# Loading the scan's input two steps ahead, and a direction's weights once per direction

## The chip, the cores and the metric

The kernel runs on all 8 cores of one Trainium2 chip. Each core takes 2 of the 16 images and works alone. The metric is device time in microseconds (us) of the slowest core; lower is better. The engines of a core are TensorE (PE in the profile, its weight loads PEld), VectorE (DVE), ScalarE (ACT), GpSimd (POOL) and SyncE (SP), which here only issues DMAs and waits. "q" behind an engine marks its queue of DMA issues.

## The reference

For an input x of [16, 128, 64, 64], float32:

```python
h = conv1x1(x, fc1_w, fc1_b)                    # 128 -> 256 channels
h = silu(depthwise3x3(h, dw_w) + dw_b)
xi, z = split(conv1x1(h, in_proj_w, in_proj_b)) # 2 x 256 channels
xi = silu(xi)
y = ss2d_core(xi, x_proj_w, dt_proj_w, dt_proj_b, A_log, Ds)
y = layernorm_c(y) * silu(z)
y = layernorm_c(conv1x1(y, out_proj_w, out_proj_b))
return conv1x1(y, fc2_w, fc2_b) + x             # 256 -> 128 channels
```

`ss2d_core` is a selective scan over the 4096 pixels of an image in two directions k (forward, and backward), with 16 states for each of 256 channels:

```python
dt, B, C = split(x_proj_w[k] @ xs)              # 16, 16 and 16 rows
dt = softplus(dt_proj_w[k] @ dt + dt_proj_b[k])
h  = h * exp(dt * A) + (dt * x) * B             # token after token, per state
y  = sum over states of h * C, + Ds * x         # the two directions are added
```

## The kernel before

**Tiling.** The 256 channels are two halves of 128 partitions. A window is 512 tokens; an image has 8 windows, and a step is one window in one direction. Steps 0 to 7 are image 0 forward, 8 to 15 image 0 backward, 16 to 23 image 1 forward, 24 to 31 image 1 backward. `Step` (L108) holds what a step does beside its scan. Each step goes through 16 states, n = 0 to 15 ("slots").

**The scan of a state.** ScalarE writes the decay exp(dt * A) (L1025); VectorE multiplies dt * x by the row of B (L1327) and scans, once for each half (L1334); GpSimd multiplies h by the row of C (L1446); TensorE adds the product, transposed, into a bank of sums (L600). Some states are swapped: GpSimd makes the product with B ahead (L1433), and ScalarE puts the decay where VectorE's product would stand (L1045). Rows of B and C come in pairs of states, broadcast by ScalarE's DMA queue from a scratch in HBM (L993); the pair of states 2m and 2m+1 is issued at slot 2m - 4.

**Beside the scan of step s**, the next step's dt is prepared: `low_ranks` (L634, TensorE, slot 1) multiplies xi of step s+1 by `low_w`; ScalarE copies the ranks (L977, slot 2); `dt_proj` (L644, slots 3 and 4) and ScalarE's L1007 and L1008 follow; the softplus stands at slot 5, and GpSimd makes dt and dt * x at slots 8 to 11. `low_ranks` writes `pre_bank`, and so waits for ScalarE's `silu_xi` (L939, slot 0) where a unit of the first part has just used that bank. Each engine runs its program in order.

**Parts around it.** The first part (the convolutions and projections up to xi and z) runs in units of 256 tokens, up to two in a step (`UNITS`); units of image 0 fill xi in place for steps 0 to 7, later ones are stored to a scratch in HBM and loaded by window. From step `DIRECT` = 8 on, xi comes by `load_window`. In the backward direction ScalarE also makes the skip term from xi of its own step (L1211, slot 4). The last part takes a window two steps after its backward scan: post1 (first norm, gating) and post2 (output projection, second norm, fc2). post2 stands in steps 10 to 17 and 26 to 31; its result is ready at slot 12 (`finish_out`, L1065), and then SyncE stores it.

**SyncE's order in step s** (the list that the change touches, L560 to 580) is: `load_window(s + 1)`, `load_z`, `load_x`, the halo rows of the next unit (`pre_in`), the stores of finished units (`pre_out`), and in post2 steps `store_out`, which waits for the result. SyncE is not in step with the other engines; it stands at whatever wait comes next. `load_window(s1)` waits for the skip, for the stored xi, for dt * x of step s1 - 2, and for the positive part of dt of step s1 - 1 (`s_lin`), and then issues four DMAs on one semaphore: xi (L518), `low_w` (L503), `dt_w` (L504) and `dt_b` (L505). `low_ranks` waits for all four. xi has two buffers, used by turns; `low_w`, `dt_w` and `dt_b` have one each.

Of the kernel before, what the change touches and what calls it, by code (L numbers as in the profile page):

```python
# [30 lines left out]
IMAGES = BATCH // CORES  # L31
P = 128
INNER, STATES, RANK, DIRS = 256, 16, 16, 2
HALVES = INNER // P
# [3 lines left out]
WINS = TOKENS // WIN  # L38
BLOCKS = WIN // P
HALF = WIN // 2  # L40
PRES = TOKENS // HALF
ROWS = HALF // W
STEPS = DIRS * WINS
# [19 lines left out]
DIRECT = WINS  # L63
# [76 lines left out]
def walk(do_step):  # L140

    for b in range(IMAGES):
        for k in range(DIRS):
            for w in range(WINS):
                do_step(Step(b, k, w))
# [6 lines left out]

def xi_in_count(s):

    return 48 if s < DIRECT else 48 + 64 * (s - DIRECT + 1)


def halo_count(q, par):
# [80 lines left out]
def wait(engine, sem, value):  # L239

    if value > 0:
        engine.wait_ge(sem, value)  # L242


def build(nc, d):

    ctx = ExitStack()
    with ctx:
        def sb(name, shape, dt=F32):
            return ctx.enter_context(nc.sbuf_tensor(name, shape, dt))  # L250
# [4 lines left out]
        def sem(name):  # L255
            return ctx.enter_context(nc.semaphore(name))
# [41 lines left out]
        xi = [sb(f"xi{i}", [P, HALVES, WIN]) for i in range(2)]  # L298
# [49 lines left out]
        def xi_at(q):  # L348

            if is_direct(q):  # L350
                return xi[q // 2 % 2][:, :, q % 2 * HALF:(q % 2 + 1) * HALF]
            return xi_out[:, :, :]

        def z_at(q):

            if q in (1, 3):
                return gated[:, :, q // 2 * HALF:(q // 2 + 1) * HALF]
            return o_t[:, :, 0:HALF] if q == 2 else z_out[:, :, :]
# [18 lines left out]
        s_xi_in = sem("xi_window_loaded")  # L377
        s_z_in = sem("z_window_loaded")
        s_x_in = sem("x_window_loaded")
        s_xi_st = sem("xi_stored")  # L380
# [20 lines left out]
        s_low = sem("low_ranks_ready")  # L401
        s_lowr = sem("low_rows_copied")
        s_dtp = sem("dt_projected")
        s_lin = sem("dt_positive_part_ready")
# [4 lines left out]
        s_dtx = sem("dtx_ready")  # L409
# [56 lines left out]
        @block.sync  # L466
        def _(sp):
            for where, what in first_constants:
                sp.dma_start(where, what).then_inc(s_first, 16)

            def load_pre(q, b, hw, par):

                top, bottom = hw == 0, hw == PRES - 1
                inner = x_halo[par][:, :, 1:W + 1]
                if top:
                    pieces = [(0, 1, None), (1, ROWS + 2, 0)]
                elif bottom:
                    pieces = [(ROWS + 1, ROWS + 2, None), (0, ROWS + 1, hw * ROWS - 1)]
                else:
                    pieces = [(0, 2, hw * ROWS - 1), (2, ROWS + 2, hw * ROWS + 1)]  # L480
                src = [d["zero_row"].rearrange("p (r w) -> p r w", r=1) if row is None
                       else d["x"][b, :, row:row + hi - lo, :] for lo, hi, row in pieces]

                wait(sp, s_conv, q - 1)
                if q == 0:

                    sp.wait_ge(s_cleared, 2)
                for (lo, hi, _), rows in zip(pieces, src):
                    sp.dma_start(inner[:, lo:hi, :], rows).then_inc(s_halo[par], 16)

            def store_pre(q, b, hw):

                tok = slice(hw * HALF, (hw + 1) * HALF)
                xi_to, z_to = xi_dram[b, :, :, tok], z_dram[b, :, :, tok]

                wait(sp, s_xia, q + 1)
                sp.dma_start(xi_to, xi_at(q)).then_inc(s_xi_st, 16)
                wait(sp, s_za, q + 1)
                sp.dma_start(z_to, z_at(q)).then_inc(s_z_st, 16)

            def load_directions_weights(k):

                sp.dma_start(low_w[:, :, :], d["low_w"][k].rearrange("(a p) n -> p a n", p=P)).then_inc(s_xi_in, 16)  # L503
                sp.dma_start(dt_w[:, :], d["dt_w_t"][k]).then_inc(s_xi_in, 16)  # L504
                sp.dma_start(dt_b[:, :], d["dt_b"][k]).then_inc(s_xi_in, 16)  # L505

            def load_window(s1, b, k, win, par, skips=0):

                src = xi_dram[b, :, :, win * WIN:(win + 1) * WIN]
                stored = 16 * (b * PRES + 2 * win + 2)  # L510


                wait(sp, s_skip, skips)
                wait(sp, s_xi_st, stored)
                wait(sp, s_dtx, 2 * (s1 - 1))
                wait(sp, s_low, s1 - 1)
                wait(sp, s_lin, 2 * s1)
                sp.dma_start(xi[par][:, :, :], src).then_inc(s_xi_in, 16)  # L518
                load_directions_weights(k)

            def load_z(p, b, win):

                src = z_dram[b, :, :, win * WIN:(win + 1) * WIN]
                stored = 16 * (b * PRES + 2 * win + 2)

                wait(sp, s_gz, 2 * p)
                wait(sp, s_z_st, stored)
                sp.dma_start(z_in[:, :, :], src).then_inc(s_z_in, 16)

            def load_x(p, b, win):  # L530

                src = x_flat[b, :, win * WIN:(win + 1) * WIN]

                wait(sp, s_fc2, p)
                sp.dma_start(x_in[:, :], src).then_inc(s_x_in, 16)

            def store_out(p, b, win):

                to = out_flat[b, :, win * WIN:(win + 1) * WIN]
                wait(sp, s_res, p + 1)  # L540
                sp.dma_start(to, result[:, :]).then_inc(s_out_st, 16)

            def pre_in(q):
                load_pre(q, q // PRES, q % PRES, q % 2)

            def pre_out(q):
                store_pre(q, q // PRES, q % PRES)


            pre_in(0)  # L550
            for where, what in constants:
                sp.dma_start(where, what).then_inc(s_const, 16)
            pre_in(1)
            load_directions_weights(0)
            for q in range(AHEAD):
                if q + 2 <= AHEAD:
                    pre_in(q + 2)
                pre_out(q)

            def step(st):  # L560

                b, k, w, s = st.b, st.k, st.w, st.s
                skips = b * WINS + k * w
                if not st.last and s + 1 >= DIRECT:
                    k1, w1 = divmod((s + 1) % STEPS, WINS)
                    load_window(s + 1, (s + 1) // STEPS, k1, w1 if k1 == 0 else WINS - 1 - w1, (s + 1) % 2, skips)
                if st.post1:
                    load_z(st.p1, st.p1 // WINS, st.p1_window)
                if st.post2:
                    load_x(st.p2, st.p2 // WINS, WINS - 1 - st.p2 % WINS)  # L570
                if st.late is not None:
                    pre_in(st.late)
                if st.finish is not None:
                    pre_out(st.finish)
                if st.early is not None:
                    pre_out(st.early)
                    if UNITS[s + 1][0] is not None:
                        pre_in(UNITS[s + 1][0])
                if st.post2:
                    store_out(st.p2, st.p2 // WINS, WINS - 1 - st.p2 % WINS)  # L580

            walk(step)
            end = IMAGES * WINS
            load_z(end - 1, IMAGES - 1, 0)
            for p in (end - 2, end - 1):
                load_x(p, IMAGES - 1, end - 1 - p)
            for p in (end - 2, end - 1):
                store_out(p, IMAGES - 1, end - 1 - p)
            sp.wait_ge(s_xi_st, 16 * IMAGES * PRES)
            sp.wait_ge(s_z_st, 16 * IMAGES * PRES)  # L590
            sp.wait_ge(s_out_st, 16 * end)
# [3 lines left out]
        def _(pe):  # L595
# [31 lines left out]
            def low_ranks(s1, par):  # L627


                pe.wait_ge(s_xi_in, xi_in_count(s1))  # L630
                if s1 < DIRECT:
                    pe.wait_ge(s_xia, 2 * s1 + 2)
                for c in range(HALVES):
                    last = mm(pre_bank[0:LOW, :], low_w[:, c, :], xi[par][:, c, :], start=(c == 0), stop=(c == HALVES - 1))  # L634
                last.then_inc(s_low, 1)
# [285 lines left out]
        def _(act):  # L921
# [219 lines left out]
            def step(st):  # L1141

                s, par, nxt = st.s, st.parity, 1 - st.parity
                for n in range(STATES):
# [62 lines left out]
                    if n == 4 and st.k == 1:  # L1207
                        wait(act, s_skip_y, st.b * WINS + st.w)
                        act.wait_ge(s_xi_in, xi_in_count(s))
                        for a in range(HALVES):  # L1210
                            last = run(skip[:, a, :], xi[par][:, a, :], ACT.Copy, scale=D_sum[:, a:a + 1])  # L1211
                        last.then_inc(s_skip, 1)
# [333 lines left out]
```

## Time and profile before

| | us |
|---|---|
| median of 3 runs | 1863.85 (1861.37 to 1871.79) |
| the profiled execution, its own time | 1861.65 |
| its span on the slowest core (core 2) | 1859.9 |
| spans of the eight cores | 1849.0 to 1859.9 |

| engine | busy us | share of the span |
|---|---|---|
| DVE | 1724.8 | 93% |
| POOL | 1640.9 | 88% |
| PE | 1421.1 | 76% |
| ACT | 1350.7 | 73% |

The span runs from the first instruction to the last of a core; the time has some 1.8 us more around it. The scan is laid out state after state; a step takes 52 to 60 us, a state of the plain kind 3.5 us of VectorE. Rows give the start in us from the span's start; in brackets stands the idle time of the engine just before the instruction, and what ended it. Times of one core are not those of another: each has its own zero.

### The profile page before, as it was taken

The numbers are of one execution on the slowest core, as the hardware profiler recorded it, in microseconds if no ns is written. First come the engines' busy times: TensorE is split into PE (matmuls) and PEld (weight loads), VectorE is DVE, ScalarE is ACT, GpSimd is POOL, SyncE is SP. The second block draws the span as 40 slices with busy tenths as digits, with TensorE's granted clock in tenths as the row PEclk, the third lists the DMA queues.
The fourth block names the chain that finished last, engine by engine and source line by source line (L and its number), as shares of the span: only waits on it lengthen the run. The fifth ranks groups of instructions, "written<-read, shape, count | busy, mean of one in ns | idle before, by whom it ended". The sixth has DMA issues, their size and how long they took to land. (4 is left out here: it accounts for less than half of the span.)

```text
span 1859.9 us, 22886 instructions; the slowest of 8 cores (1849.0 to 1859.9 us)
## 1 busy us (share of the span) xinstructions
PE 1421.1 (76%) x7012; PEld 1077.6 (58%) x7012; DVE 1724.8 (93%) x1968; ACT 1350.7 (73%) x2500; POOL 1640.9 (88%) x830
## 2 busy tenths in 40 slices
PE   5899998887778877787877777866666776776665
PEld 4687776675566655565655655644444554554553
DVE  1779999999999989999999999999999999999991
ACT  2777788887677788887878767675555678777763
POOL 0388999999999999998999999999999999999982
PEclk9988889998788899998989888776656687887786
DMA  3654555566564565655656455554455445564431
GB/s 85 204 155 186 180 187 185 167 193 208 192 202 169 170 207 162 208 184 174 211 188 199 165 186 205 187 184 172 164 177 199 157 169 195 189 202 175 169 129 34
DMA packets 111646, 328.90 MB, mean 177 GB/s; under 512 B 44982, under 2 KB 62608, under 8 KB 78756
## 3 DMA queue, kind: packets, MB, share of 16 engines
q10 hardware_dynamic: 38912, 270.55, 42.2%
q1 hardware_dynamic: 72612, 56.90, 10.7%
q8 instruction: 55, 0.90, 0.2%
q14 instruction: 67, 0.55, 0.1%
HBM read 304.35 MB, written 23.07 MB: 176 GB/s over the span
## 5 line engine op out<-in xcount | busy, mean ns | idle before, releaser
L1446 POOL TENSOR_TENSOR hc<-h,bc_rows 128x1024 f32<-128x1024 f32 x512 | 1203.7, 2365 | 163.1 <-DVE h L1334 138.4
L1334 DVE TENSOR_TENSOR_SCAN h<-decay,carry,u_bank 128x512 f32<-128x512 f32 x726 | 886.4, 1263 | 3.6 <-ACT carry L1039 3.6
L600 PE MATMUL y_bank<-ident,hc 128*128 128x128 f32 x4096 | 663.5, 318 | 245.0 <-POOL hc L1446 216.3
L600 PEld LDWEIGHTS y_bank<-ident,hc 128*128 128x128 f32 x4096 | 560.4, 165 | 414.7 <-POOL hc L1446 314.6
L1025 ACT ACTIVATE decay<-dt,A 128x512 f32<-128x512 f32 x836 | 554.0, 715 | 114.7 <-DVE h L1334 88.1
L1327 DVE TENSOR_TENSOR u_bank<-dtx_bank,bc_rows 128x512 f32<-128x512 f32 x836 | 531.4, 681 | 1.7 <-ACT dtx_bank L999 1.7
L1334 DVE TENSOR_TENSOR_SCAN h<-u_bank,carry,decay 128x512 f32<-128x512 f32 x170 | 207.6, 1263 | 22.2 <-issue 15.2
L1433 POOL TENSOR_TENSOR decay<-dtx,bc_rows 128x1024 f32<-128x1024 f32 x94 | 222.6, 2368 | 2.3 <-DMA bc_rows<-bc_scratch 2.3
L1045 ACT ACTIVATE u_bank<-dt,A 128x512 f32<-128x512 f32 x188 | 128.0, 688 | 90.6 <-DVE h L1334 89.9
L610 PE MATMUL post_bank<-x_halo,conv_w 128*128 128x256 f32 x504 | 136.4, 422 | 14.4 <-ACT xi L939 11.4
L1334 DVE TENSOR_TENSOR_SCAN h<-decay,u_bank 128x512 f32<-128x512 f32 x110 | 127.7, 1202 | 11.6 <-ACT carry L1039 11.1
L610 PE MATMUL pre_bank<-x_halo,conv_w 128*128 128x256 f32 x504 | 128.3, 397 | 2.4 <-DMA x_halo<-in_x 2.4
L634 PE MATMUL pre_bank<-xi,low_w 128*48 128x512 f32 x128 | 84.1, 794 | 56.3 <-DMA dt_b<-in_dt_b 31.0
L610 PEld LDWEIGHTS post_bank<-x_halo,conv_w 128*128 128x128 f32 x504 | 102.9, 214 | 30.2 <-issue 15.7
L610 PEld LDWEIGHTS pre_bank<-x_halo,conv_w 128*128 128x128 f32 x504 | 96.1, 202 | 15.5 <-DMA x_halo<-in_x 3.5
L644 PE MATMUL pre_bank<-low_rows,dt_w 16*128 16x512 f32 x126 | 86.7, 773 | 4.0 <-ACT dt_lin L1008 4.0
L1007 ACT ACTIVATE dt_exp<-pre_bank,dt_b 128x512 f32<-128x512 f32 x63 | 43.4, 689 | 57.8 <-PE pre_bank L644 57.6
L1428 POOL TENSOR_TENSOR dtx<-dt,xi 128x512 f32<-128x512 f32 x62 | 79.4, 1281 | 0.0
L1418 POOL TENSOR_TENSOR dt<-dt_exp,dt_lin 128x512 f32<-128x512 f32 x62 | 79.3, 1278 | 0.0
L600 PE MATMUL post_bank<-ident,o 128*128 128x128 f32 x116 | 27.2, 380 | 59.5 <-ACT o L1118 57.8
L634 PEld LDWEIGHTS pre_bank<-xi,low_w 128*48 128x48 f32 x128 | 16.5, 153 | 95.0 <-issue 57.2
L697 PE MATMUL post_bank<-out_w,gated 128*128 128x256 f32 x232 | 65.1, 409 | 4.5 <-ACT o L1082 4.3
(163 smaller groups left out, 1529.5 us busy)
## 6 DMA issues: line engine op xcount, KB each, us to landing
bc_rows<-bc_scratch ACTq DMA_DIRECT2D x256, 1024.0 KB, 5.2
xi<-xi_scratch SPq DMA_DIRECT2D x24, 512.0 KB, 6.1
z_in<-z_scratch SPq DMA_DIRECT2D x16, 512.0 KB, 6.1
z_scratch<-z_out SPq DMA_DIRECT2D x29, 256.0 KB, 6.0
xi_scratch<-xi SPq DMA_DIRECT2D x16, 256.0 KB, 3.0
xi_scratch<-xi_out SPq DMA_DIRECT2D x16, 256.0 KB, 5.9
x_in<-in_x SPq DMA_DIRECT2D x16, 256.0 KB, 6.7
out<-result SPq DMA_DIRECT2D x16, 256.0 KB, 2.1
```

The source lines that it names most:

```text
L600: return mm(out, in_, ident[:, :], is_transpose=True, start=start, stop=True, skip_group_check=True)
L610: last = mm(out, conv_w[:, tap, a * P:(a + 1) * P], x_halo[par][:, dy:dy + ROWS, dx:dx + W], start=(tap == 0), stop=False)
L634: last = mm(pre_bank[0:LOW, :], low_w[:, c, :], xi[par][:, c, :], start=(c == 0), stop=(c == HALVES - 1))
L644: mm(pre_bank[:, :], dt_w[:, a * P:(a + 1) * P], low_rows[0:RANK, :], start=True, stop=True).then_inc(s_dtp, 1)
L1025: last = run(decay[:, n % RING, a, :], dt[s % 2][:, a, :], ACT.Exp, scale=A[:, s // WINS % DIRS, a, n:n + 1])
L1045: run(u_bank[a][:, :], dt[s % 2][:, a, :], ACT.Exp, scale=A[:, s // WINS % DIRS, a, n:n + 1]).then_inc(s_sdecay, 1)
L1327: V.tensor_tensor(u_bank[a][:, :], dtx_bank[a][:, :], bc_rows[:, n % C_RING, 0, :], ALU.mult).then_inc(done, 1)
L1334: V.tensor_tensor_scan(h[:, n % RING, a, way], rows[0], rows[1], 0.0 if st.fresh else carry[:, n, a:a + 1], ALU.mult, ALU.add).then_inc(do ...
L1418: G.tensor_tensor(dt[par][:, a, :], dt_exp[:, a, :], dt_lin[:, a, :], ALU.add).then_inc(s_dt, 1)
L1428: G.tensor_tensor(dtx[:, a, :], dt[par][:, a, :], xi[par][:, a, :], ALU.mult).then_inc(s_dtx, 1)
L1433: G.tensor_tensor(decay[:, n % RING, :, :], dtx[:, :, :], bc_rows[:, n % C_RING, 0, :].rearrange("p (a n) -> p a n", a=1).broadcast_to((P, ...
L1446: G.tensor_tensor(hc[:, n % RING, :, :], h[:, n % RING, :, :], bc_rows[:, n % C_RING, 1, :].rearrange("p (a n) -> p a n", a=1).broadcast_t ...
```

## The change

`load_window` is called for step s + 2 in step s, behind the other loads and the stores of units and ahead of `store_out`. Its skip count is that of step s. It waits for dt * x of step s1 - 1, for the ranks of step s1 - 1, and only where s1 is the first step of a direction (8, 16 and 24) for the positive part of step s1 - 1 (`HALVES * s1`); there the direction's weights are loaded, ahead of xi. The first direction's weights are loaded in the setup, as before. The count of the semaphore is changed to match.

```diff
 def xi_in_count(s):
 
-    return 48 if s < DIRECT else 48 + 64 * (s - DIRECT + 1)
+    return 48 * (s // WINS + 1) + 16 * max(s - DIRECT + 1, 0)
@@
-            def load_window(s1, b, k, win, par, skips=0):
+            def load_window(s1, b, k, win, skips):
 
                 src = xi_dram[b, :, :, win * WIN:(win + 1) * WIN]
-                stored = 16 * (b * PRES + 2 * win + 2)
-
-
                 wait(sp, s_skip, skips)
-                wait(sp, s_xi_st, stored)
-                wait(sp, s_dtx, 2 * (s1 - 1))
-                wait(sp, s_low, s1 - 1)
-                wait(sp, s_lin, 2 * s1)
-                sp.dma_start(xi[par][:, :, :], src).then_inc(s_xi_in, 16)
-                load_directions_weights(k)
+                wait(sp, s_xi_st, 16 * (b * PRES + 2 * win + 2))
+                wait(sp, s_dtx, HALVES * (s1 - 1))
+                wait(sp, s_low, s1)
+                if s1 % WINS == 0:
+                    wait(sp, s_lin, HALVES * s1)
+                    load_directions_weights(k)
+                sp.dma_start(xi[s1 % 2][:, :, :], src).then_inc(s_xi_in, 16)
@@
                 b, k, w, s = st.b, st.k, st.w, st.s
-                skips = b * WINS + k * w
-                if not st.last and s + 1 >= DIRECT:
-                    k1, w1 = divmod((s + 1) % STEPS, WINS)
-                    load_window(s + 1, (s + 1) // STEPS, k1, w1 if k1 == 0 else WINS - 1 - w1, (s + 1) % 2, skips)
                 if st.post1:
@@
                     if UNITS[s + 1][0] is not None:
                         pre_in(UNITS[s + 1][0])
+                s2 = s + 2
+                if DIRECT <= s2 < IMAGES * STEPS:
+                    b2, k2, w2 = s2 // STEPS, s2 // WINS % DIRS, s2 % WINS
+                    load_window(s2, b2, k2, w2 if k2 == 0 else WINS - 1 - w2, b * WINS + k * (w + 1))
                 if st.post2:
                     store_out(st.p2, st.p2 // WINS, WINS - 1 - st.p2 % WINS)
```

## Rows read from the trace of the kernel before

**Rows 1.** The page, busy us (share of the span) and instructions of each engine.
```profile
PE 1421.1 (76%) x7012; PEld 1077.6 (58%) x7012; DVE 1724.8 (93%) x1968; ACT 1350.7 (73%) x2500; POOL 1640.9 (88%) x830
```

**Rows 2.** Waits of core 2: who waited for whom, us in all, times, longest.
```profile
PE pre_bank L634 <- DMA dt_b<-in_dt_b: 31.0, 10, 6.8
```

**Rows 3.** Timeline of SyncE's issues, steps 10 and 11 on core 2: start, us, what.
```profile
656.49 0.37 SPq L541 DMA_DIRECT2D out<-result  x1
657.03 1.71 SPq L518 DMA_DIRECT2D xi<-xi_scratch  x1
...
660.77 1.19 SPq L505 DMA_DIRECT2D dt_b<-in_dt_b  x1
675.87 0.56 SPq L528 DMA_DIRECT2D z_in<-z_scratch  x1
```

**Rows 4.** Timeline of all engines, step 11 on core 2.
```profile
665.26 0.84 ACT L939 ACTIVATE xi_out<-pre_bank,in_b 128x256 f32<-128x256 f32 x2
...
670.10 3.40 PE L634 MATMUL pre_bank<-xi,low_w 128*48 128x512 f32 x4 [6.83 <-DMA dt_b<-in_dt_b]
...
673.54 0.58 ACT L977 COPY low_rows<-pre_bank 48x512 f32<-48x512 f32 x1 [3.98 <-PE pre_bank L634]
...
680.47 1.30 ACT L1045 ACTIVATE u_bank<-dt,A 128x512 f32<-128x512 f32 x2
...
681.35 2.46 DVE L1334 TENSOR_TENSOR_SCAN h<-u_bank,carry,decay 128x512 f32<-128x512 f32 x2 [3.29 <-POOL decay L1433]
...
683.32 1.35 ACT L1211 ACTIVATE skip<-xi,D_sum 128x512 f32<-128x512 f32 x2
```

**Rows 5.** Timeline of step 11 on core 3: the projection, and VectorE's scan of state 4.
```profile
667.11 3.08 PE L634 MATMUL pre_bank<-xi,low_w 128*48 128x512 f32 x4 [2.43 <-DMA dt_b<-in_dt_b]
...
678.49 2.46 DVE L1334 TENSOR_TENSOR_SCAN h<-u_bank,carry,decay 128x512 f32<-128x512 f32 x2
```

**Rows 6.** Step 28 on core 2: stretch, its us, then PE, PEld, DVE, ACT, POOL busy, clock, DMA.
```profile
1597.50:1652.00 54.50, 39.42 (x194) 28.25 (x194) 54.39 (x62) 43.45 (x101) 51.84 (x29) 0.78 0.55 188
```

**Rows 7.** Steps 11 to 17: stretch, its us, DVE busy, clock, DMA; cores 2, 3, 4, 6, 7.
```profile
665.00:1069.10 404.10, 380.44 (x460) 0.92 0.57 188
665.40:1057.80 392.40, 380.20 (x459) 0.92 0.60 193
658.60:1063.70 405.10, 380.50 (x459) 0.91 0.57 188
...
657.70:1057.40 399.70, 380.43 (x460) 0.89 0.58 189
658.20:1062.80 404.60, 380.25 (x460) 0.89 0.59 188
```

**Rows 8.** Spans and mean granted clock of two cores.
```profile
core 2: 1859.9 us, clock 0.826
core 3: 1851.0 us, clock 0.827
```

**Rows 9.** Step 1 on core 3, then on core 0: stretch, DVE busy, clock, DMA.
```profile
126.40:182.80 56.40, 53.27 (x60) 0.81 0.53 180
...
122.20:175.20 53.00, 53.00 (x59) 0.94 0.57 186
```

**Rows 10.** Steps 10 and 12 on core 2, columns as in rows 6.
```profile
607.30:665.00 57.70, 48.28 (x248) 36.95 (x248) 54.95 (x67) 47.62 (x95) 53.53 (x30) 0.88 0.56 170
...
724.70:780.60 55.90, 43.28 (x248) 32.31 (x248) 54.83 (x68) 48.29 (x97) 53.18 (x29) 1.00 0.62 192
```

**Rows 11.** Loads of bc_rows issued from 600 to 1120 us on core 2.
```profile
DMA to landing us min/median/max: 4.3/5.8/10.7
```

**Rows 12.** Timeline of step 11, core 2: ScalarE's issue at slot 4, GpSimd's make-ahead after slot 5.
```profile
679.39 0.34 ACTq L993 DMA_DIRECT2D bc_rows<-bc_scratch  x1
...
689.75 2.38 POOL L1433 TENSOR_TENSOR decay<-dtx,bc_rows 128x1024 f32<-128x1024 f32 x1
```

**Rows 13.** The page's group of GpSimd's make-aheads: busy, mean ns, idle before, releaser.
```profile
L1433 POOL TENSOR_TENSOR decay<-dtx,bc_rows 128x1024 f32<-128x1024 f32 x94 | 222.6, 2368 | 2.3 <-DMA bc_rows<-bc_scratch 2.3
```

## The prediction, made before the changed kernel ran

> **What bounds the kernel now.** I read the page first, then the spans of the cores, the waits, SyncE's issues, and last the timelines of single steps on two cores. The page says that VectorE is busy 93% of the span and GpSimd 88% [rows 1]. The scan of VectorE is the spine; only a wait that reaches VectorE is worth anything, and GpSimd has little room behind it. What is to be seen in the table of waits is one line: TensorE waits ten times, 31.0 us in all, at L634 (the low-rank projection of the next step) for the DMA of dt_b, which is the last of the four loads of one `load_window` [rows 2].
>
> Why is that load late? SyncE's issues of one step show it [rows 3]. The four loads of step 12's window leave at 657.03 to 661.96 us, right behind the store of a result at 656.49, for which SyncE had waited. Step 11 begins for VectorE at 665.0 [rows 7], 8.5 us after that store, and the projection belongs to its first states. The projection could start when ScalarE has emptied the bank, 665.26 + 0.84 = 666.1, and it starts at 670.10, after an idle time of 6.83 that a DMA ended [rows 4]. ScalarE's queue is in order, and so its copy of the ranks waits 3.98 us, later ones wait again, and the decay that it writes for state 4 comes at 680.47. VectorE's scan of that state starts at 681.35 after 3.29 us idle [rows 4]. (The row names GpSimd's decay, which ends at about the same time; ScalarE's half at 681.1 is the one that it also needs.) The same step on core 3, where the projection waited 2.43 and began at 667.11, goes from state to state with no idle time before that scan [rows 5]. So a projection up to about 1.7 us into a step costs VectorE nothing, and one 5 us in costs over 3.
>
> **The change part by part.** Seven times in eight the three weight loads go. 25 sets become 4, so 63 issues of SyncE of some 0.4 to 1.3 us each go [rows 3]; SyncE is idle most of the time, and in themselves they give nothing. But the projection no longer waits for a fourth load behind the first.
>
> The load of xi for step s+2 now stands in step s behind the loads of z and x, the halo load and the stores of the unit just finished, and ahead of the result's store. It waits for the skip of step s (that buffer's last reader in the second direction), which ScalarE makes at 683.32, 18 us into the step [rows 4], for the projection of s+1 at state 1, and at the three turns of direction for the positive part at state 4. All are over some 30 us before the result of state 12 that SyncE needs next, so nothing that is queued behind the new wait (the result's store, then the next step's z, x and halo loads) is held. These follow the result's store as before, and lose the wait behind 4.9 us of issues [rows 3]. The load then has from about state 5 of step s to state 1 of step s+1, twelve states, some 40 us; it is certain to be there. In steps without a result to store, the old order already issued it at state 4 of the step before; there nothing changes. At a turn the weights come at about state 5 of step s, behind the last reader, and are wanted at state 1 of s+1: covered as well.
>
> What is late next at L634 is ScalarE's SiLU, which frees the bank. It ends 1.1 us into the step [rows 4], so the projection moves from 670.10 to 666.2 in step 11 of core 2, and the 3.29 us before state 4 go.
>
> **The sum.** Results are stored in steps 10 to 17 and 26 to 31, so the loads that were late are those used in steps 11 to 18 and 27 to 30. In the latter VectorE is busy 54.39 of 54.50 us [rows 6]: nothing to win. Steps 11 to 17 of all cores are in one view [rows 7]: VectorE's work is 380.2 to 380.5 us on each, but the stretch takes 392.40 on core 3, 399.70 on core 6, 404.10 on core 2, 404.60 on core 7 and 405.10 on core 4. Core 3 is the control: its projection of step 11 began 1.7 us into the step [rows 5], and none of the seven later than 2 us. The excess over core 3 is 11.7 us on core 2 and 12.7 on core 4, and 9.0 as the mean over the eight cores (the three cores not shown lie between the rows shown). I take core 3's length for all.
>
> The time is that of the slowest core. Core 2 comes from 1859.9 to 1859.9 - 11.7 = 1848.2. Core 3 at 1851.0 [rows 8] has nothing to give and becomes the slowest; it is long because of its start (step 1 takes 56.40 there at a granted clock of 0.81, against 53.00 on core 0 at 0.94 [rows 9]), and the change does not touch that. This execution, 1861.65 with 1.8 around its span, would take 1851.0 + 1.8 = 1852.8: 8.9 us less. The median of the runs is 2.2 above this execution. If its slowest core carries the mean of the stalls, it comes to 1863.85 - 8.9 = 1855.0; if it carries more of them, as the slowest of eight tends to, the end is set by the start again, at 1852.8. Between them I take 1854.0, a gain of 9.9 us or 0.53%.
>
> Two costs the trace of before does not show. First, steps 12 to 17 with every projection early: the nearest rows are step 12 of core 2 at 55.90 and step 10 of core 2 at 57.70 [rows 10], with GpSimd busy 53.2 and 53.5 in them. The lower end gives 7 x 55.9 = 391.3, 1.1 better than core 3; the upper 7 x 57.7 = 403.9, nearly nothing gained. I stay at core 3's mean of 56.06, which is a sum over seven steps. Second, the 512 KB of xi now share the DMA engines with other loads. Before, they fell together with the pairs of B and C loaded at states 14 and 0; now with those of states 4 and 6. A pair takes 5.8 us to land and 10.7 at worst in this stretch [rows 11]. The one issued at 679.39 is first used by GpSimd at 689.75, 10.4 later [rows 12]. Xi is issued 4 us or more after it, when it has all but landed. I take 0; the bounds are a gain of 1 us (the pairs of states 14 and 0 land sooner, and nobody waited for them) and a loss of 1.4 per load in the rival below.
>
> The Trainium skill ("DMA: Bandwidth & Descriptors", section on queues, rings and completion order) says that a completion mark of one DMA engine lands only after all earlier writes of that engine, across its queues. By that rule an xi load issued ahead of a pair could hold back the pair's mark though the pair itself is in place. The same page's HBM limit of about 358 GB/s per core makes 512 KB an estimated 1.5 us, which would leave the sum as it is. No run here shows the rule by itself.
>
> **Rivals.**
> 1. GpSimd or ScalarE takes the bound over: the steps settle at the 57.7 of step 10, which was not late for a DMA and yet took that long [rows 10]. For it: 53.5 us of work for GpSimd in a step of 55.9. Against it: core 3 went through seven such steps at 56.06. Time: core 2 stays the slowest with 403.9 for 404.1, so 1863.85 - 0.2, about 1863.6 and no change. Chance 0.15.
> 2. The start decides alone. A slow start as on cores 2 and 3 and one further slip of 3.4 us, the size of the one in step 1 [rows 9], sets the end at 1851.0 + 3.4 + 1.8 = 1856.2, in an execution whose stalled cores were not the slowest. Chance 0.12, no change that can be told.
> 3. Slower: the pair issued at state 4 lands late because xi is issued with it in flight. Its place is GpSimd's make-ahead after state 5 [rows 12]; its price is a us of GpSimd, which has next to no slack there, for each us beyond the 10.4. The loads that follow the skip are the 14 of the second direction. To end slower by 0.5%, each must cost (9.9 + 9.3) / 14 = 1.4 us, a pair that lands after 11.8 us, 1.1 above the longest now; from there on the kernel is slower, at 1873. Against it: make-aheads wait for a pair for 2.3 us in the whole kernel now, though pairs and xi collide in it too [rows 13]. Chance 0.06.
> 4. More than forecast: with TensorE no longer late, the waits at the ends of those steps go too, and the slow start is milder. Steps at 55.9 and a slowest core like core 2 without its stalls: 1848.2 + 1.8 - 1.1 = 1848.9; with some of step 1's 3.4 us less at the start, 1847. Chance 0.05.
>
> **How the numbers follow.** The forecast has 0.62. What this kernel's measurement can tell from no change is 0.5%, 9.3 us, so the border lies at 1854.5 and the forecast straddles it: 0.50 of it below, 0.12 above. Faster 0.50 + 0.05 = 0.55; same 0.12 + 0.15 + 0.12 = 0.39; slower 0.06. The range goes from 1846 (the best case and the spread of the start) to 1863 (rival 1 with a little gained); the forecast's own is 1850 to 1857.
>
> **What would show it.** Right: L634 never waits for a DMA in steps 9 to 30 and starts about 1.1 us into each of steps 11 to 17, ended by ScalarE; no idle time of VectorE before state 4 there; the stretch of steps 11 to 17 takes about 392 us on all eight cores; DMA sets down by 63 issues; xi's load stands near 685 in step 11. Wrong: steps 11 to 17 near 57.7 with GpSimd without a gap (rival 1); a wait of GpSimd or VectorE for bc_rows after state 5 (rival 3); equal stretches, but a slowest core whose first steps are long (rival 2).

## The result

| | before | after |
|---|---|---|
| median of 15 executions each, us | 1864.9 (1856.8 to 1877.1) | 1856.5 (1850.9 to 1863.7) |
| ratio after / before | | 0.9951, 95% interval 0.9932 to 0.9970 |
| the profiled execution, its own time | 1861.65 | 1863.72 |
| its span on the slowest core | 1859.9 (core 2) | 1861.9 (core 3) |
| spans of its eight cores | 1849.0 to 1859.9 | 1841.0 to 1861.9 |

The changed kernel was timed twice more, each time beside the kernel before on the same chip: 0.9969 (0.9955 to 0.9984) and 0.9975 (0.9961 to 0.9988). All three intervals lie below 1; the later two comparisons give 0.31 and 0.25%, not 0.49%. The forecast was 0.53%.

The profiled execution of after is longer than that of before, on its slowest core alone. That is the reason to look at all eight.

### The profile page after: what moved, and what is told of

It is laid out like the page before. It is cut to its first block, busy times and chain, and to the rows that moved or that the text cites. A ratio compares the mean times of both kernels' runs of the same rounds, so it can differ in the third digit from the quotient of the medians.

```text
span 1861.9 us, 22822 instructions; the slowest of 8 cores (1841.0 to 1861.9 us)
## 1 busy us (share of the span) xinstructions
PE 1517.8 (82%) x7012; PEld 1153.1 (62%) x7012; DVE 1724.9 (93%) x1968; ACT 1349.7 (72%) x2500; POOL 1639.8 (88%) x830
## 3 DMA queue, kind: packets, MB, share of 16 engines
q1 hardware_dynamic: 63204, 55.50, 10.2%
## 4 chain that ended last, share of the span: by engine, by line
PE 22%; POOL 21%; issue 21%; DVE 19%; ACT 12%; DMA 2%; ACTq 1%; DVEq 0%; SPq 0%; POOLq 0%
POOL hc L1444 14%; DVE h L1332 14%; PE post_bank L608 6%; DVE u_bank L1325 5%; PE y_bank L598 5%; ACT decay L1023 3%; POOL decay L1431 3%; POOL dt L1416 2%; PE pre_bank L642 2%; PE pre_bank L632 2%; ACT u_bank L1043 1%; POOL dtx L1426 1%; ACT gated L1098 1%; PE u_bank L608 1%; PE y_bank L608 1%
## 5 line engine op out<-in xcount | busy, mean ns | idle before, releaser
L598 PE MATMUL y_bank<-ident,hc 128*128 128x128 f32 x4096 | 699.2, 330 | 222.9 <-POOL hc L1444 199.9
L598 PEld LDWEIGHTS y_bank<-ident,hc 128*128 128x128 f32 x4096 | 592.0, 170 | 397.8 <-POOL hc L1444 292.9
L608 PE MATMUL pre_bank<-x_halo,conv_w 128*128 128x256 f32 x504 | 146.7, 441 | 5.6 <-DMA x_halo<-in_x 5.6
L608 PE MATMUL post_bank<-x_halo,conv_w 128*128 128x256 f32 x504 | 142.7, 438 | 6.7 <-ACT xi L937 5.6
L608 PEld LDWEIGHTS pre_bank<-x_halo,conv_w 128*128 128x128 f32 x504 | 108.0, 226 | 22.5 <-DMA x_halo<-in_x 6.5
L608 PEld LDWEIGHTS post_bank<-x_halo,conv_w 128*128 128x128 f32 x504 | 107.1, 222 | 23.9 <-issue 8.2
L632 PE MATMUL pre_bank<-xi,low_w 128*48 128x512 f32 x128 | 80.8, 766 | 23.4 <-ACT xi_out L937 18.6
L642 PE MATMUL pre_bank<-low_rows,dt_w 16*128 16x512 f32 x126 | 90.6, 806 | 2.1 <-ACT dt_lin L1006 1.8
L695 PE MATMUL post_bank<-out_w,gated 128*128 128x256 f32 x232 | 73.7, 452 | 2.1 <-ACT o L1080 1.8
L621 PE MATMUL pre_bank<-hidden,in_w 128*128 128x256 f32 x224 | 69.2, 465 | 0.0
L621 PE MATMUL post_bank<-hidden,in_w 128*128 128x256 f32 x224 | 66.0, 449 | 0.1
```

The lines of the kernel that those rows point to most:

```text
L598: return mm(out, in_, ident[:, :], is_transpose=True, start=start, stop=True, skip_group_check=True)
L608: last = mm(out, conv_w[:, tap, a * P:(a + 1) * P], x_halo[par][:, dy:dy + ROWS, dx:dx + W], start=(tap == 0), stop=False)
L621: last = mm(out, in_w[:, c, cols], of[:, c, :], start=(c == 0), stop=(c == HALVES - 1))
L642: mm(pre_bank[:, :], dt_w[:, a * P:(a + 1) * P], low_rows[0:RANK, :], start=True, stop=True).then_inc(s_dtp, 1)
```

## The profile after

The page (of core 3, the slowest): its head, the busy times, two groups of instructions (out<-in, xcount | busy, mean ns | idle before, what ended it), and SyncE's DMA queue (packets, MB, share):

```profile
span 1861.9 us, 22822 instructions; the slowest of 8 cores (1841.0 to 1861.9 us)
...
PE 1517.8 (82%) x7012; PEld 1153.1 (62%) x7012; DVE 1724.9 (93%) x1968; ACT 1349.7 (72%) x2500; POOL 1639.8 (88%) x830
...
L1431 POOL TENSOR_TENSOR decay<-dtx,bc_rows 128x1024 f32<-128x1024 f32 x94 | 222.4, 2366 | 7.6 <-DMA bc_rows<-bc_scratch 7.6
...
L608 PE MATMUL pre_bank<-x_halo,conv_w 128*128 128x256 f32 x504 | 146.7, 441 | 5.6 <-DMA x_halo<-in_x 5.6
...
q1 hardware_dynamic: 63204, 55.50, 10.2%
```

VectorE does the same work as before, 1724.9 us [rows 1]. TensorE's same 7012 instructions take 1517.8 us instead of 1421.1: the mean granted clock of this core was 0.759, where core 2 of before had 0.826 [rows 8]. The 63 weight loads are gone (SyncE's queue moves 63204 packets; it was 72612). The make-ahead group of [rows 13] now waits 7.6 us for pairs of B and C instead of 2.3, and the convolution waits for halo rows. The low-rank projection, now L632, waits for no DMA on any of the eight cores; one view of the line tells its waits over the whole kernel on core 3:

```profile
L632 PE MATMUL pre_bank<-xi,low_w x128: 592/701/1090, 49.5 to 1710.1; 128*48 128x512 f32 x128
its engine sat idle before it (us, times) until:
  ACT xi_out L937: 40.6, 26
  issue: 32.8, 77
  ACT xi L937: 9.0, 10
  ACT gated L937: 2.3, 2
```

Step 11 on core 3, the timeline; it answers to [rows 5]. VectorE's step begins at 672.9:

```profile
673.07 0.84 ACT L937 ACTIVATE xi_out<-pre_bank,in_b 128x256 f32<-128x256 f32 x2
...
673.96 2.31 PE L632 MATMUL pre_bank<-xi,low_w 128*48 128x512 f32 x4 [1.01 <-ACT xi_out L937]
...
685.88 2.44 DVE L1332 TENSOR_TENSOR_SCAN h<-u_bank,carry,decay 128x512 f32<-128x512 f32 x2
...
690.51 2.06 SPq L517 DMA_DIRECT2D xi<-xi_scratch  x1
```

The projection starts 1.06 us into the step, released by the SiLU that frees the bank. Xi for step 13 is issued 17.6 us into step 11. The core that stalled before in this step is core 2 [rows 4]; its step 11 now begins at 669.5:

```profile
670.35 2.31 PE L632 MATMUL pre_bank<-xi,low_w 128*48 128x512 f32 x4 [0.78 <-ACT xi_out L937]
...
682.49 2.44 DVE L1332 TENSOR_TENSOR_SCAN h<-u_bank,carry,decay 128x512 f32<-128x512 f32 x2
```

Its projection starts 0.9 us into the step (before: 5.1), and the scan of state 4 has no idle time before it (before: 3.29 us). Steps 11 to 17 of eight cores are 56 steps. The projection starts more than 2 us into the step in 22 of them in the profile of before, and in none in the profile of after.

Steps 11 to 17 of cores 0, 2, 3, 5 and 7, as in [rows 7] (stretch, its us, VectorE busy, clock, DMA share, GB/s):

```profile
659.10:1049.70 390.60, 380.19 (x459) 0.78 0.61 192
...
669.50:1060.60 391.10, 380.16 (x460) 0.78 0.58 192
672.90:1071.00 398.10, 380.18 (x459) 0.78 0.56 188
...
658.00:1055.20 397.20, 380.38 (x460) 0.91 0.63 189
...
657.70:1054.90 397.20, 380.32 (x459) 0.91 0.61 189
```

The mean over the eight cores went from 401.4 to 394.6. The best cores are below the 392.4 that the prediction took for all; others stand at 397 to 398, with new waits. The lower clock is not what sets core 3 apart: cores 0 and 2 had the same 0.78 and take 390.6 and 391.1. The new waits of core 3 are these (who waited for whom, us, times, longest):

```profile
DVE h L1332 <- ACT carry L1037: 8.9, 3, 4.3
POOL decay L1431 <- DMA bc_rows<-bc_scratch: 5.9, 2, 4.1
...
PE pre_bank L608 <- DMA x_halo<-in_x: 5.3, 1, 5.3
```

and nearly all of it is one step, step 12. Its timeline:

```profile
742.01 1.73 SPq L489 DMA_DIRECT2D x_halo<-in_x  x2
742.05 0.37 ACTq L991 DMA_DIRECT2D bc_rows<-bc_scratch  x1
...
748.07 1.55 SPq L517 DMA_DIRECT2D xi<-xi_scratch  x1
...
756.42 2.36 POOL L1431 TENSOR_TENSOR decay<-dtx,bc_rows 128x1024 f32<-128x1024 f32 x1 [4.07 <-DMA bc_rows<-bc_scratch]
...
758.31 3.78 PE L608 MATMUL pre_bank<-x_halo,conv_w 128*128 128x256 f32 x8 [5.26 <-DMA x_halo<-in_x]
...
773.03 0.59 ACT L1088 COPY o_t<-post_bank 128x512 f32<-128x512 f32 x1 [4.97 <-PE post_bank L598]
...
775.06 2.45 DVE L1332 TENSOR_TENSOR_SCAN h<-decay,carry,u_bank 128x512 f32<-128x512 f32 x2 [4.33 <-ACT carry L1037]
...
784.92 2.45 DVE L1332 TENSOR_TENSOR_SCAN h<-decay,carry,u_bank 128x512 f32<-128x512 f32 x2 [2.68 <-ACT carry L1037]
```

Read it from the top. The halo rows and the pair issued at state 4 leave together at 742.0; two stores of 256 KB follow, and at 748.07 the 512 KB of xi. The pair lands after 14.3 us (before: 10.7 at worst [rows 11]), past the 10.4 us at which GpSimd wants it [rows 12], and GpSimd waits 4.07. TensorE waits 5.26 for the halo rows. Its later work slides, ScalarE waits 4.97 for it, the small copy that saves the scan's last column comes late behind it, and VectorE loses 4.33 and 2.68 us at states 12 and 14. The step takes 63.1 us; the same step took 55.9 on core 2 of before [rows 10]. That core also had the longest start of the eight (its step 2 begins at 188.8 us, core 7's at 175.0), and with both the slowest core of this execution is slower than that of before.

## The experiments

For each run the mean over the eight cores of the profiled execution is given for steps 11 to 17: their length, and how long TensorE waited for DMAs at the low-rank projection and for halo rows, and GpSimd for pairs of B and C. They are summed from the traces (the idle time of the engine just before the instruction, where that DMA ended it). "Core mean" is the mean span of the eight cores over the timed executions, with its 95% interval. Rows of one block ran on the same chip, beside the kernel before.

| run | ratio to before (95%) | core mean, us | steps 11-17 | projection | halo | pairs |
|---|---|---|---|---|---|---|
| before, its profile | 1 | | 401.4 | 19.5 | 0.9 | 2.3 |
| after, its profile | 0.9951 (0.9932 to 0.9970) | 1847.3 ± 1.1 | 394.6 | 0 | 4.1 | 3.9 |
| *first block, before* | | 1851.8 ± 0.9 | | | | |
| weights_only | 0.9976 (0.9957 to 0.9996) | 1849.8 ± 1.2 | 394.8 | 4.4 | 1.0 | 2.1 |
| place_only | 0.9965 (0.9946 to 0.9984) | 1848.2 ± 1.1 | 394.3 | 0 | 4.0 | 2.9 |
| halo_first | 0.9952 (0.9932 to 0.9972) | 1845.7 ± 0.9 | 393.0 | 0 | 0 | 2.7 |
| late_xi | 0.9948 (0.9931 to 0.9965) | 1846.9 ± 1.2 | 393.7 | 0 | 2.5 | 1.7 |
| *second block, before* | | 1852.7 ± 0.8 | | | | |
| after_again | 0.9969 (0.9955 to 0.9984) | 1848.9 ± 1.1 | 393.0 | 0 | 4.5 | 2.9 |
| double_xi | 0.9972 (0.9962 to 0.9982) | 1850.0 ± 0.8 | 395.2 | 0 | 6.3 | 3.9 |
| before_halo_first | 1.0042 (1.0027 to 1.0057) | 1857.4 ± 1.4 | 402.4 | 23.5 | 0 | 1.7 |
| halo_first_late_xi | 0.9962 (0.9948 to 0.9975) | 1848.8 ± 1.5 | 394.7 | 0 | 0 | 2.4 |
| *third block, before* | | 1853.5 ± 0.8 | | | | |
| before_again | 1.0017 (0.9999 to 1.0035) | 1854.6 ± 1.4 | 399.7 | 15.6 | 0.9 | 2.1 |
| after_third | 0.9975 (0.9961 to 0.9988) | 1849.7 ± 1.1 | 394.5 | 0 | 5.3 | 3.6 |
| halo_first_again | 0.9960 (0.9946 to 0.9975) | 1850.1 ± 1.1 | 392.8 | 0 | 0 | 2.8 |
| late_xi_again | 0.9959 (0.9943 to 0.9974) | 1849.0 ± 1.4 | 393.1 | 0 | 1.6 | 2.1 |

### The two halves of the change

`weights_only`, on the kernel before (the old place, the old waits; the semaphore's count is changed to match, not shown):

```diff
                 sp.dma_start(xi[par][:, :, :], src).then_inc(s_xi_in, 16)
-                load_directions_weights(k)
+                if s1 % WINS == 0:
+                    load_directions_weights(k)
```

> One half of the change alone: a direction's weights are loaded only at its first step, but xi is still loaded one step ahead, at the old place behind the result's store. Theory P (place): the gain comes from the load standing two steps ahead; xi alone still lands 7 to 9 us after its issue at the end of a step, so some projections stay late, DMA waits at the low-rank matmul fall from 19.5 us a core in steps 11 to 17 to 5 or more, the stretch of these steps takes 395 to 398 us as the mean of the cores (before 401.4, after 394.6) and the time is 0.2 to 0.35% below before. Theory W (weights): the wait was for dt_b, the fourth load in the row; xi lands in time, the DMA waits fall below 3 us, the stretch takes 394 or less and the time is 0.5% or more below before, with the halo waits at before's 0.9 us.

`place_only`, on the changed kernel (with the old count, not shown):

```diff
-                if s1 % WINS == 0:
-                    wait(sp, s_lin, HALVES * s1)
-                    load_directions_weights(k)
+                wait(sp, s_lin, HALVES * s1)
+                load_directions_weights(k)
```

> The other half alone: load_window for step s+2 stands ahead of the result's store in step s, but every step loads the three weights again (behind the wait for the positive part of dt). Theory P: no DMA wait at the low-rank matmul in steps 11 to 17, stretch about 394 to 395 as with the whole change, time 0.4 to 0.6% below before. Theory W: the same for the wait, since both halves remove it. What tells them apart is only weights_only; this run says what the small packets cost at the new place: if they matter, the waits for the halo rows rise above the 4.1 us of after and the stretch is 396 or more.

Neither theory was wholly right about the weights. By time weights_only lies where theory P put it, 0.24% below before; its waits of 4.4 us and its stretch of 394.8 lie between what P and W said. Three cores no longer wait at the projection, or by 0.2 us at most, two wait about 2 us and two 5 to 6. Core 3 waits 20.6, mostly for xi itself (waits of core 3, steps 11 to 17):

```profile
PE pre_bank L635 <- DMA xi<-xi_scratch: 14.0, 4, 4.3
PE pre_bank L635 <- DMA dt_b<-in_dt_b: 6.6, 1, 6.6
```

Its stretch is 400.3, as long as a core's in the kernel before. So without the fourth load the first often lands in time, but not always: in 5 of the 56 steps the projection still starts more than 2 us into the step. (The slowest core of that execution was another, core 0.) place_only takes away every one of these waits, with all the small packets still there: 394.3, no wait at the projection, halo waits at 4.0 as in after. So the place alone is enough to end the waits, and the weights alone end most of them. That the place is worth more in time is likely and not shown: the core mean falls by 3.6 us with the place and by 2.1 with the weights, and the intervals touch; the stretch is as short with either, since the new place brings halo waits that weights_only does not have. Beside the new place, the weights add nothing that can be told: the whole change has 3.8 us in both blocks where it ran beside before. place_only came out at 0.35% by time, a little under the 0.4 expected at least. The small packets cost nothing visible at the new place.

### Does xi at its new place delay its neighbours?

`halo_first`: the halo load goes to the front of SyncE's list. It needs the convolution of two units earlier, which is long done.

```diff
+                if st.late is not None:
+                    pre_in(st.late)
                 if st.post1:
                     load_z(st.p1, st.p1 // WINS, st.p1_window)
                 if st.post2:
                     load_x(st.p2, st.p2 // WINS, WINS - 1 - st.p2 % WINS)
-                if st.late is not None:
-                    pre_in(st.late)
```

> The changed kernel, with the halo load of the late unit moved to the front of SyncE's list of a step, ahead of the load of z, so that it is issued behind the last step's result store and some 20 us earlier. Theory H (the xi load gives part of the gain back because it now shares the DMA engines with the halo load that TensorE needs at state 7): TensorE's waits for halo rows in steps 11 to 17 fall from 4.1 us a core to 0, the stretch goes from 394.6 to about 392.4, time 0.6 to 0.7% below before. Rival C (chance contention of the cores for the HBM, which hits whatever load is in flight): the waits move elsewhere, to bc_rows or the low-rank matmul, and the stretch stays at 394 to 395.

> Halo load first, on the changed kernel, a second time. Theory H: mean of the cores 1 to 1.5 us below after_third, no halo waits, ratio 0.994 to 0.996. Rival C (the waits only move): ratio and mean of the cores within 0.5 us of after_third's; the first run's 0.9952 against 0.9951 and 0.9969 of the changed kernel leaves that open.

`late_xi`: the window load waits for ten states of GpSimd.

```diff
+XI_SLOT = 10
@@
                 wait(sp, s_low, s1)
+                wait(sp, s_hc, (s1 - 2) * STATES + XI_SLOT)
```

> The changed kernel, with one more wait ahead of the window load: SyncE issues it only when GpSimd has made ten states of step s, about state 10, so xi no longer follows the halo load and the stores at states 3 to 5. Theory H: the halo waits fall from 4.1 us a core to 1 or less and GpSimd's waits for bc_rows from 3.9 to 2.3 or less, as before the change; the low-rank matmul still waits for no DMA (xi has 5 states, 18 us); stretch about 392.5, time 0.6% below before. Rival C: both waits stay near 4 us and the stretch at 394 to 395. If SyncE's later work were disturbed (the result's store comes 2 states later), it would show as a later store and a longer step, which I don't expect.

> Xi only after ten states, on the changed kernel, a second time. Theory H: mean of the cores 0.5 to 1.5 us below after_third, ratio 0.994 to 0.996, waits for bc_rows in the stretch 1 to 2.5 us a core. Rival C: as after_third.

`halo_first_late_xi` has both edits.

> Both extra edits together: halo load first, xi only after ten states of GpSimd. Theory H: each of them alone took away the same collision of halo rows and xi; what is left are waits for bc_rows (2.7 us a core with the halo move, 1.7 with the late xi). Together no halo wait, bc_rows 1 to 2.5, stretch 392 to 393, the time as halo_first's or at most 1 us lower. If the two remedies were for different causes, their gains add: the stretch falls below 391.5.

`double_xi` issues 512 KB more right behind xi, into a spare buffer (buffer and semaphore not shown):

```diff
                 sp.dma_start(xi[s1 % 2][:, :, :], src).then_inc(s_xi_in, 16)
+                wait(sp, s_spare, 16 * (s1 - DIRECT))
+                sp.dma_start(spare[:, :, :], src).then_inc(s_spare, 16)
```

> The changed kernel with each window load issued twice: the same 512 KB once more into a spare buffer that nobody reads, right behind the first. Theory H (the xi load at states 4 and 5 delays what is in flight beside it): the waits for halo rows and for bc_rows in steps 11 to 17 rise, from some 4 us each a core to 7 or more, the stretch from 394.6 to 397 or more, and the time is 3 to 6 us above the changed kernel's. If the place has slack for the load (my price of 0 in the prediction): waits within 1 us of the changed kernel's, stretch 394 to 395.

`after_again` and `after_third` are the changed kernel unaltered.

> The changed kernel unaltered, beside the others on one chip. If the return of the waits is a property of the order and not of one execution: halo waits of TensorE in steps 11 to 17 near 4 us a core, GpSimd's for bc_rows near 4, stretch 394 to 395, no DMA wait at the low-rank matmul, time 0.4 to 0.6% below before. If it was chance (rival C): halo waits near before's 0.9 and a stretch near 392.5.

> The changed kernel a third time, the measure for the two below on the same chip. Ratio 0.995 to 0.997; stretch 393 to 394.6; of two neighbouring cores (0 and 1, 2 and 3, and so on) mostly one waits 5 to 10 us for halo rows and the other none, as in six of eight pairs of the two profiles so far. Start of step 2 near 180 on average under theory S (it is no property of the kernel).

The halo waits are a property of the new order. They are 4.1, 4.5 and 5.3 us a core in three profiles of after and 0.9 in both of before; weights_only, with xi at the old place, has 1.0. Moving the halo load away takes them to 0 in all three kernels with that edit. Holding xi back takes them to 2.5 and 1.6, not to the 1 or less that was expected, so not all are xi's: two stores of 256 KB stand beside it as well. Doubling xi raises them to 6.3, where 7 was expected; the pairs' waits, 3.9, stay within the 2.9 to 3.9 of after. Its stretch of 395.2 is 2.2 us above after_again in the same block, but only 0.6 above the longest of after's three, and by time the kernel is 0.6 us above after_again, where 3 to 6 were expected. So theory H holds for the direction of the halo waits; the price in time that it gave is not seen.

The landing times say the same of the pair that is issued at state 4, 13 us into the step. Over the 56 steps it takes 8.0 us as a median in both profiles of before, and 8.8, 8.8 and 9.1 in the three of after; it takes more than 10.4 us in 4 and 2 of the 56 before, in 13, 14 and 15 after, and in 5 in late_xi.

What the remedies are worth is smaller, and not shown. The stretch is 393.0 and 392.8 with the halo load first, against 394.6, 393.0 and 394.5 without, but 394.7 in halo_first_late_xi, which has the halo load first too and was expected at 392 to 393. Three kernels with a remedy ran beside after on one chip: their core means lie 0.1 us below, 0.4 above and 0.7 below it (halo_first_late_xi, halo_first_again, late_xi_again), where 1 to 1.5 below was expected for halo_first_again. Only the slowest core looks better, by 0.9 to 2.1 us in the medians, with overlapping intervals. The first runs of halo_first and late_xi, 0.48 and 0.52%, fell short of the 0.6 expected. The halo waits did not move to the pairs of B and C: these waits are 2.7 and 2.8 in the two runs of halo_first, though in the first they are concentrated on three cores with 5.1 to 7.3 us. halo_first and late_xi are each faster than before in both of their runs; that either is faster than after is not shown, and rival C is not excluded by time.

### The same remedy on the kernel before

`before_halo_first`: the halo load at the front of the old list, ahead of the old window load.

> The kernel before, with the late unit's halo load moved to the front of SyncE's list, ahead of the old window load. Control for halo_first: if the gain of that move comes only from what the change brought (theory H), it gives nothing here, since TensorE waits 0.9 us a core for halo rows: stretch 401 to 402 with the old DMA waits of 19 us at the low-rank matmul, time within 0.15% of before. It may even be a little slower, as the halo load now stands ahead of the late xi load: the projection comes up to 1 us later. If instead the early halo load helps whatever else stands there, it gains 0.1% or more here too.

This one was misjudged: no gain was expected, or a loss of up to 1 us at the projection, and the kernel is slower by 0.42%. On its slowest core, steps 10 to 11, SyncE's issues and the projection:

```profile
652.25 0.36 SPq L541 DMA_DIRECT2D out<-result  x1
652.65 0.98 SPq L489 DMA_DIRECT2D x_halo<-in_x  x2
653.80 0.57 SPq L518 DMA_DIRECT2D xi<-xi_scratch  x1
...
656.75 0.42 SPq L505 DMA_DIRECT2D dt_b<-in_dt_b  x1
...
664.01 3.54 PE L634 MATMUL pre_bank<-xi,low_w 128*48 128x512 f32 x4 [4.74 <-DMA dt_b<-in_dt_b]
```

and its waits in steps 11 to 17:

```profile
PE pre_bank L634 <- DMA dt_b<-in_dt_b: 32.3, 6, 11.1
```

Two DMAs, 192 KB together, in front of a load that is already late make it later: xi is issued 1.55 us behind the result's store instead of 0.54 [rows 3], the projection starts more than 2 us into the step in 32 of 56 steps instead of 22 and 21, and the longest wait rose to 11.1 us, from 7.6 and 8.7 in the two profiles of before. It supports the reading of the kernel before: what stands ahead of that load costs. The profile shows less than the times do (its stretch is 402.4, its execution the fastest of the twelve), so how the 0.42% come about in full is not shown.

### How typical was the profile of before?

> The kernel before, unaltered, for a second profile of all eight cores. The mean over the cores fell by 4 us from before to after in the timed executions, though by 6.8 and 8.4 us in the stretch of steps 11 to 17 of the profiles. Theory S (the profile of before that the prediction rests on had more late projections than its executions have on average): here the DMA waits at the low-rank matmul come to 12 to 16 us a core (19.5 there), the stretch to 397 to 400 (401.4 there). Rival R (the stretch is 401 as a rule, and the change makes the rest of the kernel longer by 2 to 3 us): stretch 400.5 to 402.5 and the start of step 2 at 177 to 178 us, against 179 to 183 in the profiles of the changed kernels.

Theory S: the second profile gives 399.7 for the stretch and 15.6 us of waits at the projection, with step 2 starting at 181.4 on the average core (177.5 in the first; 178.7 to 184.6 in the other profiles, but for 177.8 in before_halo_first). Cores 4 and 7 of it, steps 11 to 17, span the range:

```profile
663.10:1070.70 407.60, 380.25 (x460) 0.85 0.56 186
...
664.10:1056.10 392.00, 380.10 (x459) 0.92 0.59 194
```

The profile that the prediction used had longer waits at the projection than this one, 19.5 against 15.6 us a core, in as many late projections (22 and 21 of 56). The length of the start belongs to the execution and not to the kernel: the two programs are the same up to step 5. Rival R, that the change lengthens the rest of the kernel, is not borne out: steps 2 to 10 and 18 to the end together take 1273.9 and 1274.5 us as the mean of the cores in the two profiles of before, and 1273.4, 1273.0 and 1274.1 in the three of after.

## Why the prediction was right, and where it was off

- **What bounds the kernel, and why the load is late: right.** The projection waited for a load issued behind the result's store. With the load at its new place no run waits for a DMA there, and no projection of steps 11 to 17 starts more than 2 us into its step in the three profiles of after; 22 and 21 of 56 did in the two of before.
- **The new wait holds nothing: right.** Xi leaves 17.6 us into step 11 (18 predicted), the projection starts 1.06 us into it (1.1 predicted), ended by ScalarE.
- **Steps 26 to 31 give nothing: right.** Steps 26 to 30 take 272.5 and 272.7 us as the mean of the cores in the profiles of before, 272.4, 272.3 and 272.4 in those of after.
- **The floor of the stretch: nearly.** 392.4 was taken from core 3 of before. Cores without a wait for a DMA at the projection, the halo rows or the pairs reach 390.6 to 392.1.
- **"Two costs ... I take 0": this step failed.** It asked only when the pair issued at state 4 would be wanted, found that xi comes 4 us or more behind it, and called it all but landed. The 5.8 us that it used is the median of all pairs of the stretch; the pair of state 4 alone takes 8.0 over the eight cores of the same profile, and xi is issued 3.6 us behind it as a median. It had mostly not landed, and in that place pairs now take up to 14.3 us. And the prediction did not ask about the halo rows, which stand in the same SyncE queue some 4 us ahead of xi (6.1 in the step shown) and are wanted at state 7. The term is 3.7 us more of halo waits and 1.3 more for pairs a core. Of these an estimated 1.6 us reach the stretch, 394.0 as the mean of three profiles less the 392.4 of the prediction; a wait was followed up to VectorE in one step only. Rival 3 named the right place and half the mechanism; its price of 1.4 us a load was far too high, and the kernel is not slower.
- **The excess taken from one execution: over-sized.** 9.0 us came from a profile whose cores stood at 401.4; a second has 399.7. The mean of both, 400.5, less 394.0 makes 6.5 us: 0.9 of the missing 2.5 is this, 1.6 the term above.
- **From the stretch to the time: roughly.** In the blocks where both kernels ran together the core mean falls by 3.8 us, and the median of the slowest core by 6.5 and 5.7; that the slowest core gains more than the mean fits late projections that fell on one core several at a time, and is not shown. The forecast's 9.9 us lies near the first comparison (8.4 by medians, 9.1 by the ratio) and above the later two. So that the first comparison came so near is in part luck: it is the largest of three, and the sum behind the forecast was too large by 2.5 us in the stretch. By the prediction's own border of 0.5% between faster and no change, the 0.49% and the two later results count as no change. Rival 2, the start, is one reason why the profiled execution of after is no faster; the other is step 12. Why the core mean falls by 3.8 in the timed executions and the stretch by 6.5 in the profiles stays open: it is not the rest of the kernel, which is the same within 1.5 us, and step 2 begins at 177.5 to 183.1 us as the mean of the cores, whichever of the two kernels runs, which is as much as is missing.
- **The rule of the Trainium skill** on completion marks ("DMA: Bandwidth & Descriptors", queues, rings and completion order) says that the semaphore write of a DMA lands only after every earlier write of the same DMA engine, across its queues. The prediction gave it no term of the sum. It bears on a pair issued behind xi, as the one 21.5 us into the step is: its median landing time is 5.6 and 5.7 us in the profiles of before, 8.1, 8.2 and 8.4 in those of after, and 6.3 in late_xi. That goes with the rule and as well with transfers that share the engines; no run tells a late mark from late data.

## What to carry to other kernels

Ask first which wait stands ahead of a late load in its issuing queue: here its new place ended all late projections, and fewer loads at the old place left 5 of some 22. When a large load moves to a quiet-looking stretch, list every transfer that is in flight there in all queues, with the time from issue to first use of each and the landing time at that place, not the median of a long stretch. And where the time is that of the slowest of eight cores, take the sum from two profiles of before, all cores of both: the second one makes the excess 0.9 us of 9.0 smaller, and a start of 12 us more on one core hid the gain altogether in the profile of after.

## What the runs showed of the hardware

Of two neighbouring cores (0 and 1, 2 and 3, 4 and 5, 6 and 7) mostly one waits much more than the other. In double_xi the halo waits of steps 11 to 17 are 0 on cores 0, 3, 5 and 6, and 12.0 to 13.2 on cores 1, 2, 4 and 7: exactly one of each pair. In after_again it is cores 0, 3, 4 and 7 with 6.7 to 10.2 and none on their neighbours. It is not a rule: in the first profile of after cores 4 and 5 wait 4.2 and 5.4, cores 6 and 7 wait 3.4 and 9.7. Cores 2 and 3 of double_xi, the waits of steps 11 to 17:

```profile
PE pre_bank L612 <- DMA x_halo<-in_x: 12.0, 5, 3.0
POOL decay L1435 <- DMA bc_rows<-bc_scratch: 9.8, 5, 3.0
```

are those of core 2, and core 3 has none of either kind; their stretches are 394.4 and 392.1 us. The cores run the same program on equal work, which suggests that neighbours share something that these loads need, and that one of the two comes second. That, which resource it is, and what decides who comes second, was not tried. In practice the lead of a load has to be measured on both cores of a pair: the better one may show nothing.
